# The state update of a gated graph network as z h + (1 - z) n, with 1 - z from a second sigmoid

**Profile.** The page is one execution under the profiler, slowest core; times in us unless marked ns, Lnnn a source line. Parts: engine busy times, 40 slices in busy tenths (PEclk is TensorE's granted clock), DMA queues, the critical chain, the costliest instruction groups (busy, mean ns, idle before and its releaser), DMA issues.

```text
span 996.9 us, 18030 instructions
## 1 busy us (share of the span) xinstructions
PE 891.6 (89%) x5080; PEld 692.6 (69%) x5080; DVE 891.2 (89%) x1800; ACT 701.0 (70%) x1291; POOL 836.6 (84%) x683
## 2 busy tenths in 40 slices
PE   4699899988899988998889988899889998899994
PEld 4587677766777766776667766676667766677773
DVE  4689999999999998899989999899999999999886
ACT  1676668677777777777776777777668677777774
POOL 4398888898888988889988898789988898878885
PEclk9799999999999999999999999999999999999997
DMA  5212340333203332133321333113340222303331
GB/s 132 75 33 64 69 90 3 78 78 79 65 12 76 78 77 59 24 75 75 75 54 33 75 74 75 46 34 74 75 91 27 53 54 54 54 12 64 64 60 58
DMA packets 187787, 60.95 MB, mean 61 GB/s; under 512 B 136838, under 2 KB 187660, under 8 KB 187676
## 3 DMA queue, kind: packets, MB, share of 16 engines
q1 hardware_dynamic: 185856, 58.74, 27.0%
q10 hardware_dynamic: 1756, 0.86, 0.3%
q0 software_dynamic: 64, 0.07, 0.1%
HBM read 17.70 MB, written 8.39 MB: 26 GB/s over the span
## 4 chain that ended last, share of the span: by engine, by line
POOL 28%; DVE 23%; issue 21%; PE 15%; ACT 6%; DMA 3%; DVEq 2%; ACTq 0%; POOLq 0%; SPq 0%
POOL diff L836 11%; POOL diff L841 9%; DVE half L734 4%; DVE h L762 3%; DVE cand L748 3%; DVE y L662 3%; POOL rstd L819 3%; DVE cand L758 3%; POOL h_lo L829 3%; POOL xd L849 2%; DMA nat<-half 2%; ACT n_gate L591 2%; DVE agg_lo L753 2%; DVE s L653 1%; DVE deg_sum L689 1%
## 5 line engine op out<-in xcount | busy, mean ns | idle before, releaser
L836 POOL TENSOR_TENSOR diff<-h,n_gate 128x512 f32<-128x512 f32 x160 | 237.6, 1485 | 82.3 <-DVE h L762 42.9
L591 ACT ACTIVATE n_gate<-cand,miscT 128x512 f32<-128x512 f32 x160 | 115.9, 724 | 191.6 <-DVE cand L758 190.8
L841 POOL TENSOR_TENSOR diff<-diff,z_gate 128x512 f32<-128x512 f32 x160 | 225.9, 1412 | 14.0 <-ACT z_gate L550 1.8
L829 POOL TENSOR_TENSOR h_lo<-h,h_hi 128x512 fp32r<-128x512 f32 x160 | 215.3, 1346 | 24.0 <-ACT h_hi L585 20.8
L762 DVE TENSOR_TENSOR h<-n_gate,diff 128x512 f32<-128x512 f32 x160 | 158.2, 989 | 31.0 <-POOL diff L841 31.0
L748 DVE SCALAR_TENSOR_TENSOR cand<-ps_hn,miscT,r_gate 128x512 f32<-128x512 f32 x160 | 118.5, 741 | 16.4 <-ACT r_gate L555 9.8
L555 ACT ACTIVATE r_gate<-ps_r,bias_rz 128x512 f32<-128x512 f32 x160 | 108.7, 679 | 15.3 <-PE ps_r L360 15.3
L758 DVE TENSOR_TENSOR cand<-ps_in,cand 128x512 f32<-128x512 f32 x160 | 108.8, 680 | 7.0 <-PE ps_in L360 6.9
L753 DVE TENSOR_TENSOR agg_lo<-ps_agg,agg_hi 128x512 fp32r<-128x512 f32 x160 | 108.6, 679 | 5.1 <-ACT agg_hi L560 4.7
L734 DVE SCALAR_TENSOR_TENSOR half<-h,half 128x512 f16<-128x512 f32 x128 | 104.0, 813 | 7.0 <-ACT half L544 7.0
L550 ACT ACTIVATE z_gate<-ps_z,bias_rz 128x512 f32<-128x512 f32 x160 | 107.3, 670 | 2.0 <-issue 2.0
(11 more groups left out here) (121 smaller groups left out, 2420.0 us busy)
## 6 DMA issues: line engine op xcount, KB each, us to landing
adj_raw<-in_adj_dram SPq DMA_DIRECT2D x32, 256.0 KB, 2.9
x_raw<-in_x_dram SPq DMA_DIRECT2D x32, 256.0 KB, 3.3
out_dram<-w SPq DMA_DIRECT2D x32, 256.0 KB, 2.4
nat<-half SPq DMA_TRANSPOSE x128, 3.1
weight_in<-in_L_gnn_weight_dram ACTq DMA_DIRECT2D x1, 320.0 KB, 8.6
w_ih_in<-in_L_gnn_w_ih_dram ACTq DMA_DIRECT2D x1, 192.0 KB, 7.7
w_hh_in<-in_L_gnn_w_hh_dram ACTq DMA_DIRECT2D x1, 192.0 KB, 10.9
w_in<-in_L_gnn_W_dram ACTq DMA_DIRECT2D x1, 64.0 KB
```

The costliest lines, as they stand in the source:

```text
L591: nc.scalar.activation(n_gate[:, s % 2, :], cand[:], ACT.Tanh, bias=biasT[:, 2:3]).then_inc(n_done, 1)
L829: nc.gpsimd.tensor_tensor(h_lo[:, s1 % QUADS, :], h[:, s1 % QUADS, :], h_hi[:, s1 % QUADS, :].bitcast(F32), ALU.subtract)\
L836: nc.gpsimd.tensor_tensor(diff[:], h[:, (s - 1) % QUADS, :], n_gate[:, (s - 1) % 2, :], ALU.subtract).then_inc(diff_done, 1)
L841: nc.gpsimd.tensor_tensor(diff[:], diff[:], z_gate[:], ALU.mult).then_inc(zdiff_done, 1)
```

**Starting point.**

- time, median of 3 runs: 999.88 us (998.56 to 1000.58)
- span of the profiled execution: 996.9 us
- busy: PE, DVE: 891.6 us, 891.2 us
- busy: POOL, ACT: 836.6 us, 701.0 us
- chain that ended last: POOL 28%, DVE 23%, issue 21%, PE 15%, ACT 6%

**Task.**

```python
A = (adj != 0).astype(x.dtype)
h = x
for l in range(weight.shape[0]):                 # 5 layers
    m = jnp.einsum('bnd,de->bne', h, weight[l])
    agg = jnp.einsum('bij,bid->bjd', A, m)
    # _gru_cell(agg, h, ...):
    gi = agg @ w_ih.T + b_ih
    gh = h @ w_hh.T + b_hh
    i_r, i_z, i_n = jnp.split(gi, 3, axis=-1)
    h_r, h_z, h_n = jnp.split(gh, 3, axis=-1)
    r = jax.nn.sigmoid(i_r + h_r)
    z = jax.nn.sigmoid(i_z + h_z)
    n = jnp.tanh(i_n + r * h_n)
    h = (1.0 - z) * n + z * h
```

**Modification.** The update z (h - n) + n becomes z h + (1 - z) n. ACT computes 1 - z as the sigmoid of the negated argument, from the same bank ps_z, right behind z_gate. POOL multiplies h by z_gate (kept) and then n_gate by new_gate (fresh); DVE adds the two. The bank ps_z is free for the next step once new_gate is done. The first hunks declare tiles; the hunks that only declare semaphores are left out.

```diff
--- before.py
+++ after.py
@@ -80,6 +80,7 @@
         msg_hi = sb("msg_hi", [P, LAYERS, GATES * P], F32R)
         msg_lo = sb("msg_lo", [P, LAYERS, GATES * P], F32R)
         bias_rz = sb("bias_rz", [P, 2])
+        minus_bias_z = sb("minus_bias_z", [P, 1])
         eps_tile = sb("eps_tile", [P, BATCH])
         minus_half = sb("minus_half", [P, BATCH])
 
@@ -112,9 +113,11 @@
         agg_lo = sb("agg_lo", [P, 2, COLS], F32R)
         r_gate = sb("r_gate", [P, COLS])
         z_gate = sb("z_gate", [P, COLS])
+        new_gate = sb("new_gate", [P, COLS])
         cand = sb("cand", [P, COLS])
         n_gate = sb("n_gate", [P, 2, COLS])
-        diff = sb("diff", [P, COLS])
+        kept = sb("kept", [P, COLS])
+        fresh = sb("fresh", [P, COLS])
 
 
         w = sb("w", [P, QUADS, COLS])
@@ -183,8 +187,9 @@
         rh_done = sem("rh_done")
         cand_done = sem("cand_done")
         n_done = sem("n_done")
-        diff_done = sem("diff_done")
-        zdiff_done = sem("zdiff_done")
+        new_gate_done = sem("new_gate_done")
+        kept_done = sem("kept_done")
+        fresh_done = sem("fresh_done")
         h_done = sem("h_done")
         h_hi_done = sem("h_hi_done")
         h_lo_done = sem("h_lo_done")
@@ -458,7 +463,7 @@
                         last.then_inc(adjT_mm, 1)
 
                     if here:
-                        wait(pe, z_done, n)
+                        wait(pe, new_gate_done, n)
                         product(ps_z, w_state(1), state, True, False)
                         product(ps_z, w_msgs(1), msgs, False, True).then_inc(z_mm, 1)
 
@@ -535,6 +540,7 @@
                     if first_group(before, here) and s == 0:
 
                         act.wait_ge(biases_set, 1)
+                        act.wait_ge(minus_bias_set, 1)
 
                     if l2 > 0 and there(s2, before, here, after):
                         wait(act, h_done, n + 2 - QUADS + 1)
@@ -546,8 +552,12 @@
 
                     if there(s - 1, before, here, after):
                         wait(act, z_mm, n)
-                        wait(act, zdiff_done, n - 1)
+                        wait(act, kept_done, n - 1)
                         nc.scalar.activation(z_gate[:], ps_z[:], ACT.Sigmoid, bias=bias_rz[:, 1:2]).then_inc(z_done, 1)
+                        wait(act, fresh_done, n - 1)
+
+                        nc.scalar.activation(new_gate[:], ps_z[:], ACT.Sigmoid, bias=minus_bias_z[:], scale=-1.0)\
+                            .then_inc(new_gate_done, 1)
 
                     if here:
                         wait(act, r_mm, n + 1)
@@ -606,6 +616,8 @@
             dve.wait_ge(misc_set, 1)
             nc.vector.tensor_tensor(bias_rz[:], biasT[:, 0:2], biasT[:, GATES:GATES + 2], ALU.add)\
                 .then_inc(biases_set, 1)
+            dve.wait_ge(biases_set, 1)
+            nc.vector.tensor_scalar(minus_bias_z[:], bias_rz[:, 1:2], -1.0, None, ALU.mult).then_inc(minus_bias_set, 1)
             dve.wait_ge(scalars_in, 16 * 2)
 
             def turn_weights():
@@ -758,9 +770,10 @@
                         nc.vector.tensor_tensor(cand[:], ps_in[:], cand[:], ALU.add).then_inc(cand_done, 1)
 
                     if there(s - 1, before, here, after):
-                        wait(dve, zdiff_done, n)
-                        nc.vector.tensor_tensor(h[:, (s - 1) % QUADS, :], n_gate[:, (s - 1) % 2, :], diff[:],
-                                                ALU.add).then_inc(h_done, 1)
+                        wait(dve, kept_done, n)
+                        wait(dve, fresh_done, n)
+                        nc.vector.tensor_tensor(h[:, (s - 1) % QUADS, :], kept[:], fresh[:], ALU.add)\
+                            .then_inc(h_done, 1)
 
                     if l2 == 0 and there(s2, before, here, after):
                         wait(dve, nat0_hi_done, QUADS * g2 + q2 + 1)
@@ -831,14 +844,14 @@
                             .then_inc(h_lo_done, 1)
 
                     if there(s - 1, before, here, after):
+                        wait(pool, z_done, n)
+                        wait(pool, h_done, n - 1)
+                        nc.gpsimd.tensor_tensor(kept[:], h[:, (s - 1) % QUADS, :], z_gate[:], ALU.mult)\
+                            .then_inc(kept_done, 1)
                         wait(pool, n_done, n)
-                        wait(pool, h_done, n - 1)
-                        nc.gpsimd.tensor_tensor(diff[:], h[:, (s - 1) % QUADS, :], n_gate[:, (s - 1) % 2, :],
-                                                ALU.subtract).then_inc(diff_done, 1)
-                    if there(s - 1, before, here, after):
-                        wait(pool, diff_done, n)
-                        wait(pool, z_done, n)
-                        nc.gpsimd.tensor_tensor(diff[:], diff[:], z_gate[:], ALU.mult).then_inc(zdiff_done, 1)
+                        wait(pool, new_gate_done, n)
+                        nc.gpsimd.tensor_tensor(fresh[:], n_gate[:, (s - 1) % 2, :], new_gate[:], ALU.mult)\
+                            .then_inc(fresh_done, 1)
 
                     k = next_at(s, SPREAD, here)
                     if after and k is not None:
```

More of the change, by code:

```diff
@@ L141, in resnorm_graph_kernel @@
         biases_set = sem("biases_set")
+        minus_bias_set = sem("minus_bias_set")
         weights_turned = sem("weights_turned")
```

**Outcome.** Change in run time: +6.3%.

The kernel with the change takes 1062.22 us (median of 4 runs, 1061.6 to 1062.92), against 999.54 us before (4 runs): a ratio of 1.0626, 95% interval 1.0611 to 1.0641, or 62.7 us more. The forecast was 1035 us with a range of 1010 to 1062 us. The profiled execution has a span of 1059.7 us, against 996.9 us.

A forecast was written before the change was run, and what follows sets the result against it. No engine has much room; the step-to-step state loop, through GpSimd's wait for z_gate, sets the cost. 52 us plus 14 us, about half taken back, gives +35 us: 1035 us, range 1010 to 1062.

The forecast's parts named there:

- the wait that it named: GpSimd's first product, kept, waits for z_gate's end at 532.78, 1.1 us later than diff started before.
- the heavy steps: Steps said still to fit: GpSimd's two operations from 531.68 end near 534.7, 2.3 us before VectorE's h at 537.00.
- the row from which the price was read: VectorE's h waiting for GpSimd's second operation in 47 of 160 steps; priced at 47 x 1.1 us, 52 us.
- The light steps: Steps such as that from h at 537.00 to h at 541.68, 4.7 us, said no longer to fit.
- the new loop from h to h: Half 0.5, z_gate 0.65, kept 1.4, fresh 1.4, h 0.9 and some 0.4 of hand-overs, about 5.3 us.
- 14 us for others: Some 45 further steps with little slack, said to add an estimated 0.3 us each.
- half of it back: Other idle time that shrinks in return was said to take back about half of the added time.
- The second sigmoid: On ScalarE ahead of r_gate: 0.67 us per step, 107 us against 296 us idle; may push cand a little.

**Why the prediction was wrong.**

Right were the direction and the wait that it named; wrong was the size, 35 us forecast and 62.7 us measured. What failed is the step by which the heavy steps absorb the later GpSimd operations, and with it the row from which the price was read.

**The cause: GpSimd's first product waits for z_gate, which ScalarE computes behind half and behind the tanh of the same step.** The prediction said that for this reason the new first product can't start ahead of the tanh. This held. With that wait put alone into the kernel before, and nothing else changed, the time was 1071.3 us against 999.1 us, more than the change itself costs. With z_gate alone moved ahead of half in the changed kernel it was 1015.0 us against 1062.2 us. In the changed kernel GpSimd is idle for 155.2 us ahead of this product, against 82.3 us before.

**The light steps: as forecast.** The prediction gave the new loop from h to h (h, half, z_gate, the two products, the next h) about 5.3 us, too long for a light step of 4.7 us. That step now takes 5.3 us (half, put at 0.5 us without a row, takes 0.63 us), and the light step of the third four of a group takes 5.4 us, against 5.0 us before (starts of h in the timeline, averaged over six groups). In one of these in the changed kernel h starts at 612.94, half at 613.93, z_gate at 614.47, kept at 615.22, fresh at 616.95 and the next h at 618.35, each within 0.12 us of the end of the one before it.

**The heavy steps: the step that failed.** The prediction let them absorb the delay, since in one of them GpSimd's pair ended 2.3 us before VectorE needed it. That very step did absorb it (6.7 us before, 6.2 us after), but most of the growth lies in other heavy ones. A group has five times four steps; over the third four the averages went from 4.97, 5.97, 6.00 and 7.53 us to 5.44, 6.95, 5.95 and 8.38 us; the four together grew by 2.2 us, of which 1.8 us in two steps that were already 6.0 and 7.5 us long. All 20 steps of a group grew from 119.7 to 126.7 us.

What the prediction left out is that the later GpSimd product meets other VectorE work. In these traces a VectorE sum whose two large inputs lie in SBUF and a 128x512 GpSimd operation don't run together: the one that starts second is held until the first is done. In the 7.5 us step VectorE's s, 0.68 us when free, started while fresh ran, took 1.77 us and ended 0.55 us after it. In the 6.0 us step h went from 0.68 to 1.44 us on average, started under GpSimd's xd. Before, the GpSimd pair of the 7.5 us step lay under VectorE operations that it doesn't disturb.

Over the kernel s went from 946 to 1662 ns (8 of its 32 executions held before, 29 after) and h from 989 to 1115 ns, while the sum into cand, with an input from PSUM, stayed at 680 ns. Not all meetings got more: half, also with both inputs in SBUF, fell from 813 to 709 ns. VectorE's busy time rose by 37.3 us, more than half of the 62.8 us between the spans. When s alone was made to read PSUM (which leaves out the scale and bias of the first convolution), with the same wait of GpSimd for z_gate, it took 679 ns and the kernel 1046.3 us in place of 1062.2 us. So the holding is shown to cost time. Its share of the 62.7 us isn't fixed: the kernel before wasn't run with this edit, which could save at most 8.6 us of s there.

The Trainium skill has this rule, in "SBUF — State Buffer", section "Who interferes with whom": "A DVE instruction with two SBUF inputs contends with a GpSimd instruction that reads SBUF". The trace agrees for 128x512 operations, in both orders: fresh took 1.81 us, against 1.28 us when free, where VectorE's half was 0.01 us ahead of it. For GpSimd's 128x4 d_inv it doesn't: s took 0.68 us beside it, in 21 of 32 executions before the change.

**The price was read from the wrong row.** The prediction took the 47 steps in which VectorE's h waits for the second product, times 1.1 us, added 14 us for others, took half of it back for other idle time that shrinks, and came to 35 us (half of the 66 us is 33). That row hardly moved: 31.0 us before, 32.3 us after. And VectorE's idle time didn't shrink in return but rose from 105.7 to 131.2 us. The sum without the half taken back, 66 us, lies near the measured 62.7 us by luck, since it prices a wait that didn't grow. An engine that is held within an instruction shows it as busy, not as idle, so idle time could not show this cost.

**The second sigmoid: priced at next to nothing, and half wrong.** Alone it costs 24.8 us (1023.9 us), though ScalarE had 296 us of idle time. Most of that idle time (191 us) lies ahead of tanh, and the sigmoid stands ahead of r_gate, for which cand waits; VectorE's idle time ahead of cand grew from 16.4 to 37.7 us in the changed kernel. Reading z_gate instead of ps_z, and so freeing the bank early, it cost as much (1025.3 us), so the cause is mainly ScalarE's order and not the bank. On top of the wait for z_gate it adds only about 2 us (1073.4 against 1071.3 us), presumably since by then GpSimd's chain sets the pace. In the changed kernel with z_gate ahead of half, 16 us remain over the kernel before; how they divide between the sigmoid and the place of z_gate behind tanh stays open.

**Not TensorE's clock.** TensorE's busy time rose by 31.3 us, and its mean granted clock fell from 0.989 to 0.976, with short stretches at 1.2 GHz among the steps, which otherwise run at 2.4 GHz. But the group of 20 steps that starts at 770.3 us before and at 814.4 us after ran at 2.4 GHz throughout in both kernels, and it went from 118.7 to 126.0 us, as much as the others.

**Open.** The wait and the sigmoid together, with the old form of the update, took 1073.4 us, 11 us more than the changed kernel. The two products of the new form don't need each other, and the gap between them fell from 12.5 us in all in that kernel to 0.0 us. That this is what gives the 11 us back is argued, not shown.

**What to carry to other kernels.**

A reordering of a formula helps only if the operand that it now needs first is also produced first in the program of the engine that makes it; look up that engine's order before counting the new chain. When work on GpSimd moves in time, list which VectorE instructions with two SBUF inputs it will now run beside, and price each meeting as one of the two held until the other is done. That is measured here for 128x512 operations; a 128x4 one on GpSimd held nothing up. Such holding is found by comparing mean durations of equal groups, not in the waits.

**What the runs showed that was not expected.**

- A single added wait on GpSimd made VectorE 46 us busier (891.2 to 937.2 us) without one more instruction there.
- A 128 x 512 sum on VectorE with both inputs in SBUF takes 0.68 us free and, in the changed kernel, up to 1.79 us when a 128 x 512 GpSimd operation is ahead of it; h_lo of 1.27 us, started 0.14 us earlier, made h 1.68 us long. With one input from PSUM s took 675 to 692 ns in all its 32 executions.
- The costs of the two parts, 72.2 and 24.8 us, come to 74.3 us together, and to 62.7 us in the form of the change.
